# A masked-attention and gated-update graph kernel: the order of work in the second part of each batch and in the first batch, and two subtractions moved from GpSimd to VectorE

## The chip, the cores and the metric

The kernel runs on one core of a Trainium2 chip (trn2). The metric is the device time of one execution in microseconds; less is better. A program of this kind uses five engines that run side by side and meet through semaphores: TensorE (PE, with its weight loads as PEld), VectorE (DVE), ScalarE (ACT), GpSimd (POOL) and SyncE (SP), which here only starts DMAs.

## What is computed

For each of 8 batches with 1024 nodes and 256 features, two layers run. The first is attention over a 0/1 adjacency with 8 heads of 32 features, with a residual and a layer norm. The second sums the neighbours of each node, divides by their count, and updates the node through a gate:

```python
scores = einsum('bnhd,bmhd->bhnm', q, k) * scale        # q, k, v = x @ W + b
scores = where(adj == 0, -inf, scores);  attn = softmax(scores)
x = layernorm(einsum('bhnm,bmhd->bnhd', attn, v) @ Wo + bo + x) * gamma + beta
agg = (mask / (mask.sum(-1) + eps)) @ x                 # mask = (adj == label)
out = relu(agg @ Wd.T + bd)
r = sigmoid(out @ Wri.T + x @ Wrh.T + ...);  z = sigmoid(out @ Wzi.T + x @ Wzh.T + ...)
n = tanh(out @ Wni.T + r * (x @ Wnh.T) + ...)
out = layernorm((1 - z) * n + z * x) * gamma + beta
```

## The kernel before, in words

Work on batch b is software-pipelined with work on batch b + 1. The program is a list of steps (line 1499): a step for b = -1 that only prepares batch 0, then one step for each batch. A step has two parts.

**Phase A** (the `phase_a` functions, lines 344, 544, 872 and 1137) is the attention of batch b: transposed scores for 32 groups of 4 heads (L564 on PE), their exponential (ACT, L889), a minimum with the edge mask (DVE, L1147), and the product with the values (PE, L587). The projections of batch b + 1 to queries and keys (L490, L856, L1074) are spread through it; SP copies their high and low halves into the stacked operands `qst` and `kst` with small DMAs (`move_part`, L294, 12 for each part).

**Phase B** (the `phase_b` functions, lines 381, 657, 900 and 1163) holds two things that do not depend on each other. One is the 64 score tiles of batch b + 1, which find the row maxima and sums that its softmax will need. Each tile is two matmuls (PE, L463), a fused subtraction, minimum and reduction (DVE, L1186) and an exponential with a sum (ACT, L911). Two PSUM banks `SP` and two buffers `scores` link the three: PE may be two tiles ahead of DVE, and DVE two tiles ahead of ACT. Before the first of each group of row blocks DVE makes a `bias` from the adjacency (L1179). The other is the rest of batch b: the values of b + 1 (L506), the output projection (`attended`, L531), the residual and layer norm (`add_x`, `norm`: L1117 to L1134), the neighbour sums (`neighbours`, L652), `turn_x1` (transposes, L643), `Wd` (L742), the gate's six products for each of four quarters (`products`, L754), and ACT's and DVE's parts of the gate (`hidden`, `reset_gate`, `candidate`, `update_gate`; `reset`, `join`, `combine`). Each engine's order of both is written out by hand: calls of `score_tiles(count)` between calls of the other pieces. DVE and ACT also turn the next adjacency into `edge` (`edges`, L1253) and check it (`look_through`, L942).

The neighbour sums are made of bfloat16 products in three parts of x1: its upper half, what that leaves (`rest`, L1436) and what that leaves again (`x1c`, L1442). The two subtractions are done by GpSimd in `split_x1`, in halves e = 0 and 1, four instructions in all. After them GpSimd saves x1 (L1443). Later it scales the finished half batch (`finish`, L1416, L1418).

**The first step** (b = -1, `update` = 0) runs the same phase B without the pieces of a batch b. Six of eight projections come first, SP issues the parts of group 0 (24 DMAs), then the bias row and 12 late weights (`load_late`, L333), then the parts of group 1 (36 DMAs), and only then the adjacency from block 2 on (lines 385 to 404).

**The last step** (b = 7, `prepare` = 0) has no score tiles; its phase B is the tail of the kernel.

## Time and profile before

| what | value |
|---|---|
| time, median of 3 runs | 2004.66 us (2004.60 to 2005.19) |
| the profiled execution's own time | 2004.37 us |
| its span | 2002.7 us |
| busy in the span: PE, DVE, ACT, POOL | 1781.3, 1642.5, 1361.8, 234.2 us |
| granted TensorE clock, mean | 0.94 of full |

The span is cut by stage: 0 to 162.6 us is the first step, then come seven pairs of a phase A (about 95 us) and a phase B (about 136 us), and from 1893.5 us the tail. Since the stages repeat from batch to batch, one of them (batch 4's phase A from 1102.7 us and its phase B from 1197.7 us) stands for the rest. PE's busy time counts matmuls whose ends are modelled and overlap, so a busy PE is not one at its peak. Idle time is put down to what ended last before the next instruction.

### The profile page before, as it was taken

The numbers are of one execution on the slowest core, as the hardware profiler recorded it, in microseconds if no ns is written. First come the engines' busy times: TensorE is split into PE (matmuls) and PEld (weight loads), VectorE is DVE, ScalarE is ACT, GpSimd is POOL, SyncE is SP. The second block draws the span as 40 slices with busy tenths as digits, with TensorE's granted clock in tenths as the row PEclk, the third lists the DMA queues.
The fourth block names the chain that finished last, engine by engine and source line by source line (L and its number), as shares of the span: only waits on it lengthen the run. The fifth ranks groups of instructions, "written<-read, shape, count | busy, mean of one in ns | idle before, by whom it ended". The sixth has DMA issues, their size and how long they took to land. (4 is left out here: it accounts for less than half of the span.)

```text
span 2002.7 us, 21809 instructions
## 1 busy us (share of the span) xinstructions
PE 1781.3 (89%) x7373; PEld 834.2 (42%) x7373; DVE 1642.5 (82%) x2442; ACT 1361.8 (68%) x2005; POOL 234.2 (12%) x174
## 2 busy tenths in 40 slices
PE   5579998899988999889998999989998899988995
PEld 3233354334543354433543345433544335443342
DVE  3688988898878988889887988789888898879923
ACT  2587758766777758777587766877587765877611
POOL 0000020120210120120201202012101202012012
PEclk8557999999999999999999999989999999999997
DMA  6322342134312343124420344223431244201000
GB/s 181 106 92 80 90 127 95 41 94 98 128 53 82 92 106 110 37 86 94 127 90 17 108 94 126 73 81 79 101 121 43 71 105 121 95 22 49 16 22 22
DMA packets 70644, 169.03 MB, mean 84 GB/s; under 512 B 14129, under 2 KB 26482, under 8 KB 70514
## 3 DMA queue, kind: packets, MB, share of 16 engines
q1 hardware_dynamic: 66050, 150.83, 26.2%
q0 software_dynamic: 4480, 16.78, 2.2%
q8 instruction: 59, 0.97, 0.2%
q14 instruction: 55, 0.45, 0.1%
HBM read 99.89 MB, written 17.33 MB: 59 GB/s over the span
## 5 line engine op out<-in xcount | busy, mean ns | idle before, releaser
L911 ACT ACTIVATE scores<-scores,negmax 128x1024 f32<-128x1024 f32 x512 | 586.0, 1145 | 258.5 <-DVE negmax L1186 257.3
L1186 DVE CUSTOM_DVE_ANT_0 scores<-SP,bias 128x1024 f32<-128x1024 f32 x512 | 615.6, 1221 | 141.1 <-PE SP L463 102.7
L1147 DVE TENSOR_TENSOR ground<-ground,edge 128x1024 f32<-128x1024 f32 x512 | 621.2, 1266 | 46.2 <-ACT ground L889 45.3
L889 ACT ACTIVATE ground<-SP 128x1024 f32<-128x1024 f32 x512 | 496.8, 1026 | 209.8 <-PE SP L564 205.4
L463 PE MATMUL SP<-kst,qst 96*128 96x512 f32 x1024 | 443.8, 528 | 105.1 <-DVE negmax L1186 92.7
L564 PE MATMUL SP<-qst,kst 97*128 97x512 f32 x1024 | 369.7, 468 | 13.0 <-ACT ground L889 12.1
L463 PEld LDWEIGHTS SP<-kst,qst 96*128 96x128 f32 x1024 | 192.3, 206 | 307.7 <-DVE negmax L1186 193.2
L587 PE MATMUL GB<-ground,vals 128*32 128x512 f32 x2048 | 281.5, 623 | 15.7 <-DVE ground L1147 15.0
L564 PEld LDWEIGHTS SP<-qst,kst 97*128 97x128 f32 x1024 | 173.2, 197 | 251.3 <-ACT ground L889 200.6
L1406 POOL TENSOR_SCALAR small<-mv 128x4 f32<-128x4 f32 x16 | 9.7, 606 | 911.1 <-DVE mv L1087 911.1
L1428 POOL TENSOR_SCALAR small<-mv 128x4 f32<-128x4 f32 x16 | 4.1, 259 | 788.9 <-DVE mv L1126 788.9
L911 ACT ACTIVATION_READ_ACCUMULATOR scores<-scores,negmax 128x1 f32 x512 | 95.8, 187 | 0.0
L587 PEld LDWEIGHTS GB<-ground,vals 128*32 128x32 f32 x2048 | 41.0, 109 | 115.1 <-DVE ground L1147 66.2
L742 PE MATMUL GB<-ground,wd 128*128 128x512 f32 x128 | 71.0, 684 | 20.0 <-ACT ground L935 20.0
L490 PE MATMUL GB<-xT,w_q 128*128 128x512 f32 x128 | 65.5, 638 | 12.4 <-PEq L273 12.4
L754 PE MATMUL GB<-ground,w_ni 128*128 128x512 f32 x128 | 71.5, 687 | 0.0
L1220 DVE SCALAR_TENSOR_TENSOR ground<-ground 128x512 f32<-128x512 f32 x32 | 24.2, 758 | 52.7 <-ACT ground L966 52.7
L754 PE MATMUL GB<-ground,w_nh 128*128 128x512 f32 x128 | 60.9, 598 | 6.9 <-ACT ground L949 6.9
L652 PE MATMUL GB<-edge,x 128*128 128x512 bf16 x256 | 60.9, 381 | 4.4 <-DVE x L1134 4.4
L531 PE MATMUL GB<-w_o,turned 128*128 128x256 f32 x256 | 63.8, 392 | 0.0
L490 PE MATMUL GB<-xT,w_k 128*128 128x512 f32 x128 | 62.8, 616 | 0.0
L652 PE MATMUL GB<-edge,ground 128*128 128x512 bf16 x256 | 62.2, 381 | 0.0
(125 smaller groups left out, 1862.8 us busy)
## 6 DMA issues: line engine op xcount, KB each, us to landing
adj_n<-in_adj SPq DMA_DIRECT2D x64, 512.0 KB, 3.9
kst<-adj_t SPq DMA_DIRECT2D x128, 128.0 KB, 2.4
turned<-in_adjT SPq DMA_DIRECT2D x32, 512.0 KB, 3.8
qst<-scores SPq DMA_DIRECT2D x96, 128.0 KB, 2.4
xT<-in_xT SPq DMA_DIRECT2D x8, 1024.0 KB, 8.1
kst<-x1c SPq DMA_DIRECT2D x64, 128.0 KB, 2.4
qst<-final SPq DMA_DIRECT2D x128, 64.0 KB, 2.0
adj_t<-in_adjT SPq DMA_DIRECT2D x16, 512.0 KB, 4.5
```

The source lines that it names most:

```text
L463: last = pe.matmul(SP[r % 2][:, mh * HALF:(mh + 1) * HALF], qst[g][0:KROWS, h % GH, t * P:(t + 1) * P], kst[g][0:KROWS, h % GH, mh * HALF: ...
L490: last = pe.matmul(GB[bank][:, :], w0["qk"[k]][:, c, g * P:(g + 1) * P], xT[:, c, nh * HALF:(nh + 1) * HALF], start=(c == 0), stop=(c == D ...
L531: last = pe.matmul(GB[bank][:, t * D:(t + 1) * D], hT[i // 2][:, c, (2 * (i % 2) + t) * P:(2 * (i % 2) + t + 1) * P], w0["o"][:, c, :], st ...
L564: last = pe.matmul(SP[p % 2][:, e * HALF:(e + 1) * HALF], kst[g][0:SROW + 1, h, t * P:(t + 1) * P], qst[g][0:SROW + 1, h, nh * HALF:(nh + ...
L587: last = pe.matmul(GB[k % 2][h * HD:(h + 1) * HD, :], vals[:, tw, f:f + HD], probs[w % PSLOTS][:, h, :], start=(tw == 0), stop=(tw == NT - 1))
L652: mm = pe.matmul(GB[2 + dh][:, :], part if x == 2 else upper(part), edge[:, 4 * e + k, mh * HALF:(mh + 1) * HALF], start=(first and k == 0 ...
L742: last = pe.matmul(GB[2 + oh][:, :], wd[:, c, oh * P:(oh + 1) * P], aggT[mh][:, c, :], start=(c == 0), stop=(c == DC - 1))
L754: mm = pe.matmul(GB[bank][:, :], w1[w][:, c, o], v[:, c, :], start=(first and c == 0), stop=(last and c == DC - 1))
L889: act.activation(probs[q % PSLOTS][:, 2 * hp:2 * hp + 2, :], SP[p % 2][:, :].rearrange("p (h n) -> p h n", h=2), ACT.Exp).then_inc(s["prob ...
L911: act.activation(scores[u % SLOTS][:, :], scores[u % SLOTS][:, :], ACT.Exp, scale=-1.0, bias=negmax[:, h, t:t + 1], accum_out=rowsum[:, h, ...
L1147: dve.tensor_tensor(tile, tile, bc(edge[:, t, j % NH * HALF:(j % NH + 1) * HALF], [P, 2, HALF]), ALU.min).then_inc(s["prob_masked"], 1)
L1186: dve.tensor_tensor_reduce(out=scores[u % SLOTS][:, :], in0=SP[ring(u) % 2][:, :], in1=bias[t % BIAS_SLOTS][:, :], scale=-1.0, scalar=-NEG ...
```

## The change

It has four parts. (1) The two subtractions (`rest`, `x1c`) move from GpSimd's `split_x1` to DVE, as `second_part(e)` and `third_part(e)`. (2) PE's, DVE's and ACT's order of phase B is rewritten in smaller units: `neighbours`, `turn_x1`, `dense` (the product with `Wd`), each product of the gate and each step of `combine` are called one at a time. The work is the same. (3) The biases of row blocks 0 and 1 are made at the end of phase A. (4) The first step has an order of its own: keys first, only 256 query columns ahead of the first tile, the adjacency blocks before the late weights, and values and projections between the score tiles.

```diff
 # SyncE, first step
-                for k in "qkv":
+                for k in "qk":
...
+                for i in range(2):
+                    sp.dma_start(adj_n[i][:, :], ...)
+                sp.dma_start(w0["v"][:, :, :], ...)
...
+                def first_loads():
+                    move_part(0, 1)
+                    move_part(0, 0, slice(0, FIRST_QUERIES), "stack_first")
+                    move_part(0, 0, slice(FIRST_QUERIES, N))
+                    load_adj(0, 2)
+                    move_part(1, 0, slice(0, HALF))
+                    move_part(1, 0, slice(HALF, N))
+                    move_part(1, 1)
+                    load_adj(0, 3)
+                    load_adjT(0, 0)
+                    load_adj(0, 4)
+                    load_setup()
...
+                    load_adj(0, 7)
+                    load_late()
 # TensorE, first step
+                def first_tiles():
+                    for i in range(4):
+                        project(0, i)
+                    score_tiles(1)
+                    for i in range(4, 8):
+                        project(0, i)
+                        score_tiles(1)
+                    pe.wait_ge(s["wv_in"], 16)
+                    for i in range(4):
+                        values(0, i)
+                        score_tiles(1)
+                    score_tiles(27)
...
 # TensorE, phase B: waits go with the units, which are called singly
+                def neighbours(mh, dh, e, x):
...
+                    if mh == 0 and x == 1:
+                        pe.wait_ge(s["rest_made"], up("rest_made", e + 1))
+                    if mh == 0 and x == 2:
+                        pe.wait_ge(s["x1c_made"], up("x1c_made", e + 1))
...
+                    values(n, 1)
+                    values(n, 2)
+                    score_tiles(2)
+                    values(n, 3)
+                    neighbours(0, 1, 0, 0)
+                    score_tiles(2)
+                    neighbours(0, 1, 1, 0)
+                    neighbours(0, 0, 0, 0)
+                    score_tiles(1)
...
+                    dense(0, 0)
+                    score_tiles(2)
+                    reset_x(0)
+                    score_tiles(1)
+                    dense(0, 1)
+                    score_tiles(2)
+                    hidden(0)
+                    reset_out(0)
+                    new_out(0)
+                    score_tiles(1)
+                    update_x(0)
+                    update_out(0)
...
+                    turn_x1(1, 0)
+                    turn_x1(1, 1)
+                    score_tiles(1)
+                    dense(1, 0)
+                    finish_first()
+                    score_tiles(2)
+                    dense(1, 1)
...
 # VectorE
+                def second_part(e):
+                    half = slice(4 * e, 4 * e + 4)
+                    dve.wait_ge(s["normed"], up("normed", 4 * (e + 1)))
...
+                    dve.tensor_tensor(rest[:, half, :], x1[:, half, :], upper(x1[:, half, :]), ALU.subtract)
+                def third_part(e):
...
+                    dve.tensor_tensor(x1c[:, half, :], rest[:, half, :], upper(rest[:, half, :]), ALU.subtract)
...
+                            if more_to_come and q >= QUARTERS * NT - 2 * BIAS_AHEAD and q % 2 == 1:
+                                make_bias((q - QUARTERS * NT) // 2 + BIAS_AHEAD)
...
+                    score_tiles(1)
+                    add_x(1)
+                    normalise(3)
+                    score_tiles(2)
+                    add_x(2)
+                    add_x(3)
+                    norm(0)
+                    second_part(0)
+                    score_tiles(2)
+                    norm(1)
+                    third_part(0)
+                    second_part(1)
+                    third_part(1)
+                    score_tiles(9)
+                    agg_in(0, 0)
...
+                    score_tiles(2)
+                    finish_norm(before, (0, 1))
+                    score_tiles(4)
+                    reset(2)
 # GpSimd, split_x1
-                        pool.tensor_tensor(rest[:, half, :], x1[:, half, :], upper(x1[:, half, :]), ALU.subtract)
...
-                        pool.tensor_tensor(x1c[:, half, :], rest[:, half, :], upper(rest[:, half, :]), ALU.subtract)
+                    pool.wait_ge(s["normed"], up("normed", NT))
```

## Rows read from the trace of the kernel before

**Rows 1.** Windows by stage: length, each engine's busy us (instructions), clock, DMA share, GB/s

```profile
79.00:162.60 83.60, 60.80 (x105) 25.80 (x104) 73.14 (x130) 70.86 (x121) 0.00 (x0) 0.50 0.18 63
1102.70:1197.70 95.00, 92.33 (x492) 36.97 (x494) 88.67 (x93) 65.45 (x76) 10.96 (x7) 0.96 0.36 101
1197.70:1251.10 53.40, 50.21 (x226) 28.58 (x220) 46.01 (x87) 35.58 (x59) 11.64 (x9) 1.00 0.43 126
1251.10:1283.40 32.30, 31.30 (x90) 16.07 (x89) 25.77 (x42) 25.51 (x45) 0.00 (x0) 1.00 0.28 103
1283.40:1334.10 50.70, 41.49 (x112) 19.91 (x110) 39.91 (x76) 39.08 (x68) 7.20 (x5) 0.93 0.07 22
1893.50:2002.70 109.20, 79.71 (x271) 37.36 (x267) 36.73 (x76) 16.67 (x24) 24.61 (x19) 0.90 0.07 22
```

**Rows 2.** Who waited for whom, 36 to 80 us: us, times, longest

```profile
DVE bias L1179 <- DMA adj_n<-in_adj: 13.2, 1, 13.2
```

**Rows 3.** Timeline of SP in the first step: start, us, queue, line, operation

```profile
20.31 7.60 SPq L294 DMA_DIRECT2D qst<-scores  x12
...
68.98 1.08 SPq L321 DMA_DIRECT2D adj_n<-in_adj  x2
```

**Rows 4.** DMA issues of the page: operation, KB each, median us from issue to landing

```profile
kst<-x1c SPq DMA_DIRECT2D x64, 128.0 KB, 2.4
```

**Rows 5.** Timeline of DVE in the first step: tiles 8 (behind the bias) and 12

```profile
72.56 0.69 DVE L1179 TENSOR_SCALAR bias<-adj_n 128x1024 bf16<-128x1024 int32 x1 [13.24 <-DMA adj_n<-in_adj]
...
79.02 1.22 DVE L1186 CUSTOM_DVE_ANT_0 scores<-SP,bias 128x1024 f32<-128x1024 f32 x1 [0.70 <-PE SP L463]
```

**Rows 6.** Groups of instructions, 1197.7 to 1334.1 us: busy, mean ns | idle before

```profile
L1186 DVE CUSTOM_DVE_ANT_0 scores<-SP,bias 128x1024 f32<-128x1024 f32 x64 | 77.0, 1221 | 16.9 <-PE SP L463 12.4 <-ACT scores L911 2.4 <-issue 1.7
...
L1436 POOL TENSOR_TENSOR ground<-x 128x1024 f32<-128x1024 f32 x2 | 4.2, 2084 | 1.2 <-DVE x L1134 1.2
L1442 POOL TENSOR_TENSOR x1c<-ground 128x1024 bf16<-128x1024 f32 x2 | 3.7, 1889 | 0.0
...
L1220 DVE SCALAR_TENSOR_TENSOR ground<-ground 128x512 f32<-128x512 f32 x4 | 2.8, 690 | 4.9 <-ACT ground L966 4.9
```

**Rows 7.** DVE's mask, same shape and input types, in phase A: ns min/median/max

```profile
L1147 DVE TENSOR_TENSOR ground<-ground,edge x64: 1173/1216/3392, 1102.7 to 1195.8; 128x1024 f32<-128x1024 f32 x64
```

**Rows 8.** Timeline of DVE and POOL at the two norms

```profile
1209.27 1.35 DVE L1134 TENSOR_SCALAR x<-x,mv,rstd 128x256 f32<-128x256 f32 x4
...
1210.84 1.89 POOL L1436 TENSOR_TENSOR ground<-x 128x1024 f32<-128x1024 f32 x1
...
1211.68 2.17 DVE L1134 TENSOR_SCALAR x<-x,mv,rstd 128x256 f32<-128x256 f32 x4
```

**Rows 9.** Timeline of DVE at both ends of phase B: first and last of 64 tiles

```profile
1197.75 1.23 DVE L1186 CUSTOM_DVE_ANT_0 scores<-SP,bias 128x1024 f32<-128x1024 f32 x1
...
1200.34 0.69 DVE L1107 TENSOR_TENSOR turned<-GB,recip 128x512 f32<-128x512 f32 x1 [1.36 <-PE GB L587]
...
1332.82 1.22 DVE L1186 CUSTOM_DVE_ANT_0 scores<-SP,bias 128x1024 f32<-128x1024 f32 x1
```

**Rows 10.** Timeline of PE: neighbour sums, two products with a tile between, a wait

```profile
1213.11 1.90 PE L652 MATMUL GB<-edge,x 128*128 128x512 bf16 x8
...
1261.13 1.88 PE L754 MATMUL GB<-ground,w_ri 128*128 128x512 f32 x4
...
1263.31 1.88 PE L754 MATMUL GB<-ground,w_ni 128*128 128x512 f32 x4
...
1287.38 3.68 PE L742 MATMUL GB<-ground,wd 128*128 128x512 f32 x4 [2.78 <-ACT ground L935]
```

**Rows 11.** Timeline of DVE and POOL in the tail, 1962.5 to 1966.5 us

```profile
1962.86 2.84 DVE L1220 SCALAR_TENSOR_TENSOR ground<-ground 128x512 f32<-128x512 f32 x1 [2.58 <-ACT ground L966]
...
1962.79 2.36 POOL L1418 TENSOR_TENSOR final<-final,row_b 128x1024 f32<-128x1024 f32 x1
```

**Rows 12.** Every bias of the run: ns min/median/max

```profile
L1179 DVE TENSOR_SCALAR bias<-adj_n x64: 677/686/695, 27.2 to 1772.9; 128x1024 bf16<-128x1024 int32 x64
```

More of the change, by code:

```diff
@@ L58 @@
 ALL_01 = N // 4
-N_CONST = 5
-N_LATE = 12
+N_CONST = 4
+N_SETUP = 5
+N_LATE = 7
 PAIRS = QUARTERS * NT * 2
@@ L655, in neighbours, with dense @@
                         mm.then_inc(s["agg_ps"], 1)
+                def dense(mh, oh):
+                    if not attend:
+                        return
+                    if mh == 0:
+                        pe.wait_ge(s["agg_sb"], up("agg_sb", 3 + oh))
+                    else:
+                        pe.wait_ge(s["x1T_sb"], up("x1T_sb", 3 + oh))
+                    for c in range(DC):
+                        last = pe.matmul(GB[2 + oh][:, :], wd[:, c, oh * P:(oh + 1) * P],
+                                         aggT[mh][:, c, :], start=(c == 0), stop=(c == DC - 1))
+                    last.then_inc(s["wd_ps"], 1)
@@ new lines, in products, with reset_x @@
+                def products(q, bank, w, v, first, last):
+                    o = slice(q % 2 * P, (q % 2 + 1) * P)
+                    for c in range(DC):
+                        mm = pe.matmul(GB[bank][:, :], w1[w][:, c, o], v[:, c, :], start=(first and c == 0),
+                                       stop=(last and c == DC - 1))
+                    return mm
+                def reset_x(q):
+                    if update:
+                        mh = q // 2
+                        pe.wait_ge(s["x1T_sb"], up("x1T_sb", 2 * (mh + 1)))
+                        if mh == 1:
+                            pe.wait_ge(s["out_sb"], up("out_sb", 3))
+                        if q > 0:
+                            pe.wait_ge(s["rt_made"], up("rt_made", q))
+                        if attend and not before and q == 0:
+                            pe.wait_ge(s["late_in"], 16 * N_LATE)
+                        products(q, R_BANK[mh], "rh", x1Ts[mh], True, False)
@@ L700, in phase_b @@
+                    neighbours(0, 1, 1, 1)
+                    neighbours(0, 1, 1, 2)
+                    turn_x1(0, 0)
+                    score_tiles(1)
+                    turn_x1(0, 1)
                     score_tiles(2)
[L701 to L704 removed]
+                    neighbours(1, 0, 0, 0)
+                    neighbours(1, 0, 1, 0)
@@ L1271, in set_up @@
                             dve.tensor_scalar(wd[:, c, :], wd[:, c, :], gamma0[:, c:c + 1], None, ALU.mult).then_inc(s["setup_made"], 1)
-                    if not update:
-                        for i in range(6):
-                            low_part(n, i)
-                    score_tiles(1)
-                    if attend:
-                        normalise(QUARTERS - 1)
-                    add_x(1)
-                    score_tiles(2)
-                    add_x(2)
-                    add_x(3)
@@ new lines, in phase_b @@
+                    score_tiles(2)
+                    agg_in(0, 1)
+                    score_tiles(9)
+                    agg_in(1, 0)
+                    score_tiles(4)
+                    agg_in(1, 1)
+                    score_tiles(3)
+                    edges(0)
+                    score_tiles(1)
+                    edges(1)
+                    score_tiles(1)
+                    reset(0)
+                    join(0)
+                    edges(2)
+                    score_tiles(3)
@@ new lines, in phase_b @@
+                    difference(0)
+                    gated(0)
+                    score_tiles(2)
+                    combine(0)
+                    score_tiles(1)
+                    reset(1)
+                    score_tiles(1)
+                    join(1)
+                    edges(3)
+                    score_tiles(2)
+                    difference(1)
+                    edges(4)
+                    gated(1)
+                    score_tiles(1)
+                    combine(1)
+                    score_tiles(1)
@@ new lines, in phase_b @@
+                    edges(5)
+                    finish_stats(before, (0, 1))
+                    score_tiles(2)
+                    finish_norm(before, (0, 1))
+                    score_tiles(4)
+                    reset(2)
+                    edges(6)
+                    score_tiles(2)
+                    round_shift(0)
+                    shift_out(0)
+                    edges(7)
+                    score_tiles(1)
+                    join(2)
+                    score_tiles(2)
+                    difference(2)
```

643 lines of the change are left out of this document (334 added, 309 removed).

## The prediction

> **What bounds the kernel now.** I read the windows by stage first [rows 1]. The first step takes 162.6 us. Then come seven pairs of phase A and phase B, of which one of each is shown, and the tail of 109 us. In phase A DVE is busy 88.7 of 95.0 us, so it is the bound. In phase B, 136.4 us from 1197.7 to 1334.1, no engine fills the time: DVE is busy 46.0 + 25.8 + 39.9 = 111.7 us, ACT 100.2 and PE 123.0, which overstates PE, since its matmuls' ends are modelled and overlap. So phase B is three engines of nearly equal load that wait for each other; 24.7 us of it is DVE's idle time, 7.4 in the front (up to 1251.1, neighbour sums) and 17.3 in the back (gate). The groups of that stretch [rows 6] say what the waits are: DVE's score tiles wait 12.4 us for PE and 2.4 for ACT, and DVE's `reset` waits 4.9 us for ACT's gate. In the first step the waits [rows 2] show 13.2 us for one adjacency block, and the timeline of SP says why the first is so long: that load is issued only at 68.98, behind all the small copies [rows 3].
>
> **The first step.** Its start does not move: the first tile needs 24 small copies before and after, and 12 of them take SP 7.60 us [rows 3]. The next gate is the last of the 72 copies, which the tiles of group 1 (from tile 12 on) need. Now SP issues 72 copies and one load: 6 x 7.60 + 0.4 = 46.0 us from 20.31, so the last is out at 66.3. Such a copy lands 2.4 us later [rows 4], and a tile's matmuls at half clock (0.50 in the window, [rows 1]) with the hand-over to DVE are an estimated 1.4 us: tile 12 starts on DVE at 70.1. Before it started at 79.02 [rows 5]. The tiles 8 to 11, late before because their bias came at 72.56, fit in ahead, since block 2 is now loaded at about 43. Gain 8.9 us. Loading Wv behind xT may give up to 1 us, not counted. From tile 12 on the same 83.6 us of work remains, with DVE busy for 73.1 of it and PE at half clock; the late loads are hidden by 30 us of tiles. I take 0 there, with 3 us either way. **First step: -9.**
>
> **The two subtractions.** GpSimd takes 2.08 and 1.89 us for them [rows 6]. On DVE the nearest row is the mask, with the same 128x1024 float32 output, one float32 and one bfloat16 input: median 1.22 us [rows 7]. Bounds: 1.17 (its minimum) and 3.39 (its maximum, beside GpSimd). I take 1.22: four of them add 4.9 us to DVE in each phase B. Two things come back: the second norm took 2.17 us where the first, with GpSimd's subtraction not yet running, took 1.35 [rows 8], so 0.8; and the bias of block 1 (0.69, [rows 12]) leaves phase B. The bias of block 0 was hidden under the wait for PE's first tile and saves nothing. In phase A the two biases stand where PE's output projection is late anyway; I price them at 0, and at 1.4 us a batch if that cover is gone, as DVE is the bound there. Net load in the front +3.4 us.
>
> **The front of phase B.** I laid the new order out by hand from these durations, from DVE's first tile on. `add_x(1)` now fills the 1.36 us before `normalise` [rows 9], but the wait comes back two pieces later, since PE delivers the output projection when it did before. Then DVE does norm, three subtractions in a row and no tile for 4.9 us; PE, two tiles ahead at most, stops behind its seventh tile with 23 of 24 neighbour blocks of four to go, 0.9 us each by [rows 10] (eight in 1.90 us). From there both need some 32 us. Counted from the first tile [rows 9], tile 8 starts at 25.4 us in my layout (22.9 in the trace) and tile 28 at 56.5 (54.4): +2.1 us, the 3.4 less 1.3 of waits that the later blocks hide.
>
> **The back of phase B.** A product of the gate with one tile takes PE 1263.31 - 1261.13 = 2.18 us [rows 10], while a tile takes DVE 1.2 [rows 6]. Before, PE went through 12 products at one tile each (DVE waiting), and later stood still: 2.78 us for ACT's copy of the turned x1 [rows 10], with the clock then at half for a while (0.93 in that window, [rows 1]). In the new order three products run together with the wait of `reset(0)` (2.2 us idle in my layout), the other resets are called after ACT is done, the turns come one tile earlier than `dense(1, 0)` (1.2 us of idle PE in place of 2.8), and `finish_norm` is followed by four tiles. Laid out: tile 42 at 87.3 (86.4), tile 45 at 96.2 (96.9), tile 50 at 106.3 (111.0), the last at 131.8 (135.1, [rows 9]). So the 17.3 us of DVE's idle time fall to 11.8: -5.5. With the front, -3.4 a batch. A layout by hand leaves out small latencies and clock dips, which only lengthen it; I take **-2.5 a batch**, and seven phases B give -17.5.
>
> **The tail.** Without tiles the units stand bare. The subtractions are faster on DVE (-0.5), but `hidden(0)` now waits 1.1 us for ACT's `out_block` with no product between, and `turn_x1`, `dense` and the copies chain up for 0.5: **+1.**
>
> **Sum.** -9 - 17.5 + 1 = -25.5 us against the profiled execution's 2004.37, so 1978.9; the median, 2004.66, stands 0.3 above. Forecast 1979.
>
> **A rule against it.** The tail shows a `reset` of 2.84 us that otherwise takes 0.69, beside GpSimd's scaling [rows 11, 6], and one mask of 3.39 us [rows 7]. So DVE can be held for the length of a GpSimd instruction. The Trainium skill, "SBUF — State Buffer", section "Who interferes with whom", says that DVE instructions with two SBUF inputs, or in a two-port mode, and GpSimd's that read SBUF exclude each other for a whole instruction. By that rule the four subtractions are safe, GpSimd having nothing long left to do beside them, and the trace agrees in that the norm was stretched.
>
> **Rivals.** (a) *Slower: the front loses and the back wins nothing.* DVE becomes the bound of phase B: its load rises by 3.4 us, all of it on the path, less the 0.8 that the order of DVE's last pieces ahead of phase A may hide: +2.6 x 7 = 18.2, with -9 and +1 that is 2014.9. It decides once the back gives under about 1 us, for the total is zero at +1.1 a batch. For it: the front is at 46.0 busy of 53.4 before anything is added. Against: 17.3 us idle in the back. 0.11. (b) *Only the first step gains*, phase B staying as long: 2004.7 - 8 = 1996.7. 0.17, and a third of that is nearer than 0.2% to no change. (c) *Held by GpSimd.* The bias of block 7 now comes one tile after `finish_norm`, so just when GpSimd's scaling of 2.4 us begins [rows 11]; none of the 64 biases was ever stretched [rows 12]. Held for up to 2.4 us in six batches: +14, which leaves 1993 to 1995. By the Trainium skill's rule above it would be so, as a bias can run in a two-port mode. 0.10; two tiles of slack are there against it. (d) *The back gains double*: idle time from 17.3 to 8 us, -7 a batch, 1948. 0.10. (e) *The first step gains nothing*, for instance because its tiles are held by half clock from the start and all copies finish before they matter: 1988. 0.05. My forecast keeps 0.47, with 1965 to 1994 as its own range.
>
> **Range and chances.** What a measurement here can tell from no change is 0.2%, 4 us: 2000.7 and 2008.7. Faster: 0.47 + 0.11 of (b) + (c) + (d) + (e) = 0.83. Same: 0.06 of (b). Slower: 0.11. The range leaves out (a), half of (d) and the edges of (b): 1952 to 2001.
>
> **What would show each step.** First step: tile 12 on DVE near 70 us, and the step's end near 154 instead of 162.6; wrong if that is over 158. Subtractions: four DVE instructions of 1.2 us, none over 1.5, and norms of 1.35 us both times. Phase B: 134 us or less from first to last tile, with DVE busy 114 to 115; DVE's idle time in the back down by 4 to 6 us, and tile 28 at 56 to 57. If phase B is 138 us or more, (a) holds. Bias 7 over 1 us shows (c). Tail: 108 to 111 us. The forecast is wrong if phase B stays within 1 us of 136.3, or if phase A grows by more than 1 us.

## The result and the profile after

The changed kernel takes 1993.67 us (median of five runs, 1987.9 to 1995.27) against 2004.66: ratio 0.9943, 95% interval 0.9927 to 0.9958. It is faster by 11 us, where 25.5 us were forecast; the sign was right, and the time lies within the range. Its profiled execution took 1993.62 us of its own time, span 1992.1.

The windows by stage, as [rows 1] has them of before (columns: stretch, its length, busy time and instructions of PE, PEld, DVE, ACT and POOL, granted clock, DMA share, GB/s):

```profile
37.20:69.10 31.90, 25.03 (x73) 15.11 (x72) 18.46 (x30) 18.31 (x31) 0.00 (x0) 0.87 0.66 161
69.10:159.60 90.50, 63.53 (x117) 29.17 (x117) 73.35 (x130) 71.15 (x121) 0.00 (x0) 0.50 0.29 97
1092.00:1188.90 96.90, 94.43 (x494) 37.73 (x497) 89.12 (x93) 66.30 (x77) 10.98 (x7) 0.95 0.35 97
1189.00:1246.70 57.70, 51.79 (x227) 28.76 (x220) 49.95 (x91) 36.25 (x61) 3.58 (x5) 0.97 0.38 112
1246.70:1321.50 74.80, 68.61 (x199) 34.99 (x198) 65.93 (x115) 64.00 (x109) 7.16 (x5) 1.00 0.19 64
1876.60:1992.10 115.50, 84.28 (x277) 38.52 (x275) 39.49 (x81) 16.33 (x24) 17.17 (x15) 0.87 0.06 21
```

They are: the first tiles; the first step from tile 12 on; one phase A; the front of one phase B (to tile 28); its back; the tail. To add up, a finer cut is needed. This table is made from the starts of DVE's score tiles and masks in the four profiled executions that matter (the last stage ends with the start of the last instruction, some 3 us before the span's end):

| us | before | after | subtractions back on GpSimd (e4) | e11 |
|---|---|---|---|---|
| first step, to its last tile | 160.5 | 157.5 | 155.0 | 148.0 |
| eight phases A, first to last mask | 732.7 | 749.3 | 742.9 | 739.4 |
| seven phases B, first to last tile | 943.6 | 919.6 | 873.7 | 873.7 |
| from tile to mask and mask to tile | 55.5 | 50.3 | 50.0 | 50.0 |
| tail, from the last mask | 107.0 | 112.3 | 113.0 | 108.8 |
| sum | 1999.3 | 1989.0 | 1934.6 | 1919.9 |

So of after against before: first step -3.0, phases B -24.0, hand-overs (from phase to phase) -5.2, phases A +16.6, tail +5.3; sum -10.3. Forecast were -9, -17.5, 0, 0 and +1. Three of these terms want an explanation, and the third column shows a fourth thing that the sum alone hides: with the subtractions left on GpSimd, and all else as in the change, the kernel gains 63 us and not 11.

Each column is one execution, and a stage can differ by some us between two of them with the same instructions: the first step, the same in after, e1, e3, e4, e5, e6 and e9, takes 157.5, 158.1, 157.5, 155.0, 156.3, 157.2 and 155.1 us to its last tile. The phases B in which the clock is full agree within 0.1 us (e4, e7, e11).

**First step.** Tile 12 starts at 69.14, forecast was 70.1, before 79.02 [rows 5]. The lead is then lost: from tile 12 to the last tile it is 88.3 us now and 81.5 before. DVE's groups in that stretch, after and then before:

```profile
L1359 DVE CUSTOM_DVE_ANT_0 scores<-SP,bias 128x1024 f32<-128x1024 f32 x52 | 62.2, 1222 | 16.5 <-PE SP L504 9.1 <-ACT scores L1053 7.2
```

```profile
L1186 DVE CUSTOM_DVE_ANT_0 scores<-SP,bias 128x1024 f32<-128x1024 f32 x52 | 62.1, 1222 | 10.3 <-ACT scores L911 5.1 <-PE SP L463 5.0
```

The same 52 tiles at the same 1.22 us, but 16.5 us of idle time ahead of them instead of 10.3: 4.1 us more are put down to PE and 2.1 to ACT. Where the waits for ACT come from is in DVE's timeline, then ACT's, three tiles behind an `edges`:

```profile
78.07 1.23 DVE L1359 CUSTOM_DVE_ANT_0 scores<-SP,bias 128x1024 f32<-128x1024 f32 x1 [0.27 <-PE SP L504]
79.22 0.08 DVE L1359 DVE_READ_ACCUMULATOR2_ANT negmax<- 128x1 f32 x1
80.33 1.22 DVE L1359 CUSTOM_DVE_ANT_0 scores<-SP,bias 128x1024 f32<-128x1024 f32 x1 [1.03 <-ACT scores L1053]
...
76.68 1.15 ACT L1053 ACTIVATE scores<-scores,negmax 128x1024 f32<-128x1024 f32 x1 [1.23 <-DVE negmax L1359]
...
77.83 1.13 ACT L1084 ACTIVATE adj_t<-adj_t,minus_half 128x1024 int32<-128x1024 int32 x1
...
78.96 1.13 ACT L1053 ACTIVATE scores<-scores,negmax 128x1024 f32<-128x1024 f32 x1
```

There are two score buffers, so DVE's tile at 80.33 needs the exponential of two tiles before, which ends at 80.09. It is late by ACT's `look_through` (L1084, 1.13 us) at 77.83. In the same round DVE had its own extra work, `edges` and a bias, three tiles earlier, when ACT had to wait 1.23 us for it. So each round pays for both, one after the other.

The waits for PE have a source of their own. Twelve set-up products, which ran ahead of tile 12 in before, stand behind tile 36 in the new first step. PE in before, then PE and DVE in after:

```profile
51.77 1.03 PE L676 MATMUL GB<-w_o,cols 128*128 128x256 f32 x4
52.64 0.95 PE L681 MATMUL GB<-beta,wd 128*128 128x1 f32 x8
...
106.37 1.91 PE L810 MATMUL GB<-w_o,cols 128*128 128x256 f32 x4
108.07 1.71 PE L815 MATMUL GB<-beta,wd 128*128 128x1 f32 x8
...
110.88 1.23 DVE L1359 CUSTOM_DVE_ANT_0 scores<-SP,bias 128x1024 f32<-128x1024 f32 x1 [2.33 <-PE SP L504]
```

They take nearly twice as long there, at half clock, and the tile behind them waits 2.33 us.

**Front of phase B.** PE's timeline, then DVE's:

```profile
1206.64 1.03 PE L713 MATMUL GB<-edge,x 128*128 128x512 bf16 x4
1207.32 0.81 PE L504 MATMUL SP<-kst,qst 96*128 96x512 f32 x2
1211.45 1.11 PE L504 MATMUL SP<-kst,qst 96*128 96x512 f32 x2 [3.32 <-DVE negmax L1359]
1212.36 1.08 PE L713 MATMUL GB<-edge,x 128*128 128x512 bf16 x2
...
1205.35 1.37 DVE L1282 TENSOR_SCALAR x<-x,mv,rstd 128x256 f32<-128x256 f32 x4
1206.64 1.22 DVE L1311 TENSOR_TENSOR x1c<-ground 128x1024 bf16<-128x1024 f32 x1
1207.78 1.22 DVE L1302 TENSOR_TENSOR ground<-x 128x1024 f32<-128x1024 f32 x1
1209.03 1.23 DVE L1311 TENSOR_TENSOR x1c<-ground 128x1024 bf16<-128x1024 f32 x1
1210.17 1.22 DVE L1359 CUSTOM_DVE_ANT_0 scores<-SP,bias 128x1024 f32<-128x1024 f32 x1
```

The subtractions have the forecast duration, 1.22 us, and the norm is no longer stretched [rows 8]. But while DVE does one norm and three subtractions PE has no free buffer for 3.32 us, and behind that its matmuls are slow: two bfloat16 products take 1.08 us at 1212.36 where four took 1.03 at 1206.64. The granted clock from 1211.0 to 1216.0 is 0.66, and it is 1.00 in the 21 us ahead of 1210. In all seven phases B a stretch at half clock of 3.4 us (five times) or 6.8 us (twice) follows at this place; before had none here. It had others in its back instead, one of 3.4 us in the first phase B and two in each of the other six, which are gone in after. What these were worth no run separates from the new order.

**Rival (c), the held bias,** did occur. The bias of block 7 took 1.93 us in all seven phases B with tiles; the other 57 took 0.69, as all 64 did before [rows 12]. The line's durations, minimum, median and maximum:

```profile
L1292 DVE TENSOR_SCALAR bias<-adj_n x64: 676/686/1942, 22.8 to 1758.6; 128x1024 bf16<-128x1024 int32 x64
```

Its timeline in one of them, DVE and then GpSimd:

```profile
1291.38 1.94 DVE L1292 TENSOR_SCALAR bias<-adj_n 128x1024 bf16<-128x1024 int32 x1
...
1290.40 2.36 POOL L1625 TENSOR_TENSOR final<-final,row_g 128x1024 f32<-128x1024 f32 x1 [3.12 <-DVE final L1243]
```

### The profile page after: what moved, and what is told of

It reads as the page before. It is cut to its first block and busy times, and to the rows that moved or that the text cites. A ratio compares the mean times of both kernels' runs of the same rounds, so it can differ in the third digit from the quotient of the medians.

```text
span 1992.1 us, 21909 instructions
## 1 busy us (share of the span) xinstructions
PE 1793.9 (90%) x7373; PEld 844.1 (42%) x7373; DVE 1674.7 (84%) x2474; ACT 1363.0 (68%) x2005; POOL 169.0 (8%) x142
## 5 line engine op out<-in xcount | busy, mean ns | idle before, releaser
L504 PE MATMUL SP<-kst,qst 96*128 96x512 f32 x1024 | 436.0, 523 | 96.1 <-DVE negmax L1359 80.0
L605 PE MATMUL SP<-qst,kst 97*128 97x512 f32 x1024 | 386.7, 487 | 3.8 <-ACT ground L1031 1.4
L628 PE MATMUL GB<-ground,vals 128*32 128x512 f32 x2048 | 288.3, 637 | 12.4 <-DVE ground L1323 12.1
L605 PEld LDWEIGHTS SP<-qst,kst 97*128 97x128 f32 x1024 | 182.8, 207 | 255.4 <-ACT ground L1031 198.5
L713 PE MATMUL GB<-edge,x 128*128 128x512 bf16 x256 | 75.0, 441 | 3.7 <-DVE x L1282 3.7
L726 PE MATMUL GB<-ground,wd 128*128 128x512 f32 x128 | 61.1, 599 | 6.6 <-ACT ground L1077 6.6
L713 PE MATMUL GB<-edge,x1c 128*128 128x512 bf16 x256 | 64.6, 381 | 0.0
L733 PE MATMUL GB<-ground,w_ri 128*128 128x512 f32 x128 | 60.9, 598 | 2.9 <-ACT ground L1091 2.7
L547 PE MATMUL GB<-w_v,xT 128*128 128x256 f32 x256 | 61.5, 388 | 1.0 <-ACT vals L1063 1.0
```

The lines of the kernel that those rows point to most:

```text
L504: last = pe.matmul(SP[r % 2][:, mh * HALF:(mh + 1) * HALF], qst[g][0:KROWS, h % GH, t * P:(t + 1) * P], kst[g][0:KROWS, h % GH, mh * HALF: ...
L547: last = pe.matmul(GB[i % 2][:, t * D:(t + 1) * D], xT[:, c, (2 * i + t) * P:(2 * i + t + 1) * P], w0["v"][:, c, :], start=(c == 0), stop= ...
L605: last = pe.matmul(SP[p % 2][:, e * HALF:(e + 1) * HALF], kst[g][0:SROW + 1, h, t * P:(t + 1) * P], qst[g][0:SROW + 1, h, nh * HALF:(nh + ...
L628: last = pe.matmul(GB[k % 2][h * HD:(h + 1) * HD, :], vals[:, tw, f:f + HD], probs[w % PSLOTS][:, h, :], start=(tw == 0), stop=(tw == NT - 1))
L713: mm = pe.matmul(GB[2 + dh][:, :], part if x == 2 else upper(part), edge[:, 4 * e + k, mh * HALF:(mh + 1) * HALF], start=(first and k == 0 ...
L726: last = pe.matmul(GB[2 + oh][:, :], wd[:, c, oh * P:(oh + 1) * P], aggT[mh][:, c, :], start=(c == 0), stop=(c == DC - 1))
```

## The experiments

Times are medians; ratios are to the kernel before, run on the same chip. The stage figures are of the profiled executions.

### e1: biases 0 and 1 back in phase B

```diff
-BIAS_AHEAD = 2
+BIAS_AHEAD = 0
```

> Undoes one part: the biases of blocks 0 and 1 are made in phase B again. In the changed kernel the eight phases A take 16.6 us more than before in all, which I had priced at 0. Theory C (clock): phase A is longer because its first half-clock stretch is 10.2 us instead of 6.8, so the two biases (about 1.4 us of VectorE in a phase) are hidden as forecast: phase A stays at 94 to 96 us, phase B grows by 0 to 0.7 us, total 1994 to 1999. Theory D (VectorE's load): the biases are the cost, phase A goes back to 93.0 us (-1.4 to -2.4 in each of seven), and the total is 1984 to 1990.

1996.73 us, ratio 0.9959 (0.9946 to 0.9972). The phases A still take 93.9 to 95.6 us (mean of the six full ones 94.6; after 95.2, before 93.1), and phases B grow by 0.9 us each. Phases with half clock at the same places differ by 0.2 us: 94.2 with the biases in phase B and 94.4 with them in phase A where one stretch follows 17 us in, 95.6 and 95.8 where two follow. Theory D falls: the biases are a small part of what lengthens phase A. The total differs from after's by less than the two intervals, so of this part it can only be said that it costs nothing and brings at most a few us.

### e2: ACT's adjacency pieces beside DVE's, first step alone

```diff
-                        score_tiles(8)
+                        score_tiles(11)
                         for i in range(NT):
                             look_through(i)
-                            score_tiles((4, 4, 4, 8, 4, 4, 4, 15)[i])
+                            score_tiles((4, 4, 8, 4, 4, 4, 4, 12)[i])
```

> First step alone: ScalarE's eight pieces that read an adjacency block (1.13 us each) are called three tiles later, so that each stands beside VectorE's next `edges` and bias instead of one tile behind the last. Theory P (place in the chain of two buffers): in the changed kernel each of them makes VectorE wait about 0.8 us three tiles after its own `edges`; now both engines are busy with extra work at the same time. The first step's last tile comes 4 to 6 us earlier (157.5 to 151.5 - 153.5), total 1988 to 1990. Rival H (half clock): TensorE at 0.50 sets the pace from tile 12 on, the last tile stays within 1 us of 157.5, and the total stays at 1993 to 1994.

1981.67 us, ratio 0.9888 (0.9872 to 0.9905). The last tile starts at 149.5 instead of 157.5. DVE's group from tile 12 on, in a stretch whose clock is 0.50 throughout as before:

```profile
L1359 DVE CUSTOM_DVE_ANT_0 scores<-SP,bias 128x1024 f32<-128x1024 f32 x52 | 61.7, 1222 | 9.7 <-PE SP L504 6.9 <-ACT scores L1053 2.4 <-issue 0.3
```

The idle time put down to ACT falls from 7.2 to 2.4 us. Theory P holds, and rival H falls: from tile 12 to the last tile it is 80.9 us at half clock, and 88.3 in after. The gain is larger than expected, 8.0 us against after and 5.5 against e4, whose first step is that of after. ACT's eight calls are the same; only their place by three tiles is new. The total is 6 us below the 1988 to 1990 that were expected. The rest of its 12 us goes with the clock: the first phase A takes 92.6 us in place of 94.2, and two phases B have no half-clock stretch.

### e3: a filler at the end of phase B

```diff
                     score_tiles(2)
+                    if prepare:
+                        pe.wait_ge(s["nh_sb"], up("nh_sb", 4))
+                        products(3, 3, "nh", x1Ts[1], True, True)
                     turn_shift(1)
```

> Adds work that changes nothing: TensorE repeats the product of `hidden(3)` (1.9 us, result not read) in the 3.2 us that it stands idle between the last score tile and `turn_shift(1)`. Theory C (clock): this idle time is what makes the half-clock stretch at the start of phase A 10.2 us long instead of 6.8; with the filler it is 6.8 or less, phase A takes 93 to 94 us in place of 94.4 to 95.8, total 1980 to 1988. Rival D (VectorE's load in phase A): nothing moves, 1993 to 1994, or up to 1 us a batch more if the filler delays the first transposed scores.

1990.45 us, ratio 0.9924 (0.9895 to 0.9952). The half-clock stretch at the start of phase A is 6.8 us long in every batch, where it was 10.2: so far the theory is right. But the phases A hardly shorten (mean 95.1 after 95.2), and the total, whose four runs lie between 1984.65 and 1996.04, is not clear of after's and above the 1980 to 1988 that were expected. One phase of this run took 94.0 and another 95.3 with the same work:

```profile
391.80:485.80 94.00, 91.30 (x484) 36.18 (x483) 87.44 (x92) 66.42 (x77) 10.96 (x7) 0.96 0.35 99
856.60:951.90 95.30, 92.62 (x484) 36.70 (x483) 87.56 (x92) 66.42 (x77) 10.96 (x7) 0.95 0.35 97
```

What sets them apart is a second stretch at half clock in the longer one, 30.8 us after its first mask. This led to e9.

### e4: the four subtractions back on GpSimd

```diff
 # VectorE, phase B
                     norm(0)
-                    second_part(0)
                     score_tiles(2)
                     norm(1)
-                    third_part(0)
-                    second_part(1)
-                    third_part(1)
                     score_tiles(9)
 # GpSimd, split_x1, the lines of before
+                        pool.tensor_tensor(rest[:, half, :], x1[:, half, :], upper(x1[:, half, :]), ALU.subtract).then_inc(s["rest_made"], 1)
...
+                        pool.tensor_tensor(x1c[:, half, :], rest[:, half, :], upper(rest[:, half, :]), ALU.subtract).then_inc(s["x1c_made"], 1)
```

> Undoes one part: the four subtractions go back to GpSimd, everything else stays in the new order. Theory F (front bound by VectorE): 4.9 us of VectorE's work in each phase B go, 0.8 comes back in the second norm; tile 28 starts 2 to 3 us earlier in each phase B (57.4 - 59.0 to 55 - 56), the half-clock dip behind tile 7 goes, the back keeps its pace: total 1976 to 1986. Rival W (waits): the new order of TensorE wants the third part of the first half four blocks after the first piece, and GpSimd delivers it some 4 us later than VectorE did; TensorE waits for it, tile 28 stays at 57 or later, and the total is 1993 to 2002.

1940.99 us, ratio 0.9687 (0.9671 to 0.9703): 53 us faster than after. The front and the back of one phase B, to be read against the fourth and fifth row of after (whose fifth reaches 1.3 us further; to the last tile's start after's back takes 73.5 us):

```profile
1157.60:1209.00 51.40, 50.02 (x227) 28.34 (x220) 44.87 (x88) 36.09 (x61) 11.51 (x9) 1.00 0.41 122
1209.00:1282.40 73.40, 68.38 (x199) 35.03 (x198) 64.61 (x114) 62.90 (x107) 7.18 (x5) 1.00 0.19 66
```

The front takes 51.4 us instead of 57.7, the back the same 73.4, with the same DVE work in it. The clock is 1.00 in all seven phases B. DVE's norms keep 0.41 us each in them, though GpSimd works again: in the new order two score tiles stand between the norms, where before had one, and GpSimd has finished. So the 0.8 us "back" of my prediction belonged to the order, not to this part. In the tail, with no tiles between, one norm is stretched to 1.98 us. Rival W falls: PE doesn't wait for GpSimd's parts. Theory F had the direction and not the size: tile 28 starts at 51.4 and not at 55 to 56, and the total is 35 us below the 1976 to 1986 that were expected. Of the difference from after, about 46 us are in the phases B. Another 6.4 in phases A and 2.5 in the first step are at places that this edit doesn't touch.

### e5: a filler in the front

```diff
                     neighbours(0, 1, 0, 0)
-                    score_tiles(2)
+                    score_tiles(1)
+                    if prepare:
+                        for i in range(3):
+                            for k in range(4):
+                                pe.matmul(GB[2][:, :], upper(x1[:, k, 0:P]), edge[:, k, 0:HALF], start=(k == 0), stop=(k == 3))
+                    score_tiles(1)
```

> Adds work that changes nothing: in each phase B with tiles TensorE runs three blocks of four bfloat16 products (0.95 us each at full clock, result overwritten) in the 3.3 us that it stands idle behind tile 6 while VectorE does the second norm and three subtractions. The run with the subtractions on GpSimd was 53 us faster; their 4.9 us on VectorE explain 34 of these over seven phases. Theory C: the remaining 1.5 to 3 us per phase come from the half-clock stretch (3.4 or 6.8 us) that follows this idle time; with the filler the stretch is gone, tile 28 starts at 55.5 to 56.5 instead of 57.4 to 59.0, total 1980 to 1986. Rival Q (queueing): the remaining time is TensorE having fallen behind its blocks; the filler cannot help, tile 28 stays at 57.4 or later, total 1993 or more.

1978.72 us, ratio 0.9873 (0.9856 to 0.9889): 15 us faster than after, with 84 products more and nothing taken away; 12 us of it are in the phases B.

```profile
1178.70:1234.90 56.20, 52.88 (x239) 29.43 (x232) 49.65 (x91) 36.07 (x61) 3.59 (x5) 1.00 0.39 112
```

No phase B has a half-clock stretch any more, and they take 129.6 us on the mean: 1.8 less than after (131.4) and 4.8 more than e4 (124.8). Theory C holds, rival Q falls. That is the whole price of the subtractions in a phase B: 4 x 1.22 = 4.9 us of DVE's time, and the clock, 1.8 us. PE shows the first part as two stops in after's front, 1.54 us behind the first norm and subtraction and 3.32 us behind the second norm; e4 has neither.

### e6: a tile between the subtractions

```diff
                     norm(1)
+                    score_tiles(1)
                     third_part(0)
+                    score_tiles(1)
                     second_part(1)
+                    score_tiles(1)
                     third_part(1)
-                    score_tiles(9)
+                    score_tiles(6)
```

> Keeps the subtractions on VectorE but puts one score tile between each of the last three instead of running them in a row. Theory C: TensorE is never more than 2 us without a free buffer, so the half-clock stretch goes, and only VectorE's 4.9 us stay: tile 28 at 55 to 56 (57.4 to 59.0 in the changed kernel, 51.4 with GpSimd), phase B 128 to 129.5 us, total 1975 to 1984. Rival V (VectorE's load alone): the order is worth nothing, tile 28 at 57 or later, total 1991 to 1995.

1980.31 us, ratio 0.9874 (0.9858 to 0.9891). Tile 28 is at 55.7 in one phase B and at 56.8 to 57.2 in the other six; there the half-clock stretch has moved to 28 us after the first tile. The total is in the expected 1975 to 1984, but tile 28 and the phases B (130.3 us on the mean, 128 to 129.5 expected) are not. PE's longest stop in the front is 1.54 us, as theory C wanted, and a stop of 1.39 us at 25 us is followed by half clock in six of the seven phases all the same. The place of the subtractions alone is worth 7.5 us in the phases B and 13 us in all; why the rest comes elsewhere is open.

### e7: subtractions on GpSimd, and the first step and tail mended

```diff
 # TensorE, first step: the set-up products, which stood in one block behind tile 36
-                    score_tiles(27)
+                    score_tiles(23)
...
+                        if c == 0:
+                            score_tiles(1)
...
+                    score_tiles(1)
...
+                        if oh == 0:
+                            score_tiles(1)
...
 # last step alone
+                    if not prepare:
+                        reset_out(3)
                     new_out(3)
...
```

with e2's and e4's edits.

> Subtractions on GpSimd (1941.0 measured), ScalarE's adjacency pieces three tiles later in the first step (1981.7 against 1993.7 measured), TensorE's set-up products of the first step, which stand in one block of 4.5 us at tile 36 and let VectorE idle for 2.3 us, split over four tiles, and in the last step alone `reset_out(3)` ahead of `new_out(3)`. If the terms add: 1941 - 8 (first step) - 1 to -2 (products split) - 1 to -2 (tail) = 1929 to 1932. If the first step's gain was partly the clock's luck: 1933 to 1937.

1932.48 us, ratio 0.9641 (0.9625 to 0.9658). From tile 12 to the last tile of the first step it is 79.9 us (80.9 in e2), the tail is 1.2 us shorter than in e4. The total is 0.5 us above the 1929 to 1932 of terms that add.

### e8: the subtractions on DVE in the old order

```diff
 # VectorE, phase B of the kernel before; GpSimd's two loops are gone
                     norm(0)
+                    second_part(0)
                     score_tiles(1)
...
                     norm(1)
+                    third_part(0)
+                    second_part(1)
+                    third_part(1)
                     score_tiles(9)
```

> One part alone, in the kernel before: the four subtractions go from GpSimd to VectorE, at the places they have in the changed kernel (one behind the first norm, three behind the second); order, biases and first step stay old. Theory: the part costs 6 to 7 us per phase B in either order, so this is slower than before by 35 to 55 us, 2040 to 2060. Rival: in the old order TensorE comes to its neighbour blocks later and VectorE's 4.9 us lie partly beside waits that are there anyway (7.4 us in the front), so it costs 2 to 4 us per phase: 2018 to 2033. A second rival, that the old order itself gained from VectorE being free of GpSimd's stretching: 2005 or less.

2043.7 us, ratio 1.0193 (1.0176 to 1.021). The seven phases B take 985.3 us, 6.0 more each; tile 28 is at 59.9 to 61.0, against 54.4. The theory holds: this part alone makes the kernel 39 us slower, and in the new order it costs 53 (about 42 and 46 of them in the phases B).

### e9: a filler in phase A

```diff
+                        if before and q == NT + LAG:
+                            pe.wait_ge(s["counts_sb"], up("counts_sb", 1))
+                            for i in range(2):
+                                for k in range(4):
+                                    pe.matmul(GB[3][:, :], edge[:, k, 0:P], edge[:, k, 0:HALF], start=(k == 0), stop=(k == 3))
                         attend_values(q - LAG)
```

> The changed kernel with work that changes nothing in phase A: where TensorE stands idle some 2 us (27 to 29.5 us after the first mask, in every batch), it runs two blocks of four bfloat16 products (0.95 us each). In six of the profiled phases A of this change and its variants that took 95.3 to 95.8 us, a half-clock stretch of 3.4 us begins 29.8 to 30.9 us after the first mask; those without it took 94.0 to 94.7. Theory C (clock): the stretch goes and with it 1.0 us in such a phase: no phase A over 94.8 us, their mean down from 95.2 to 94.4, total 1988 to 1991. Rival N (the stretch and the lost time only come together by chance, or the delay is at the filler's own place): phases A stay at 94.4 to 95.8, or grow by the filler, total 1993 to 1998.

1982.18 us, ratio 0.9891 (0.9874 to 0.9907). The same 3.4 us of a phase A, after and then e9:

```profile
1355.00:1358.40 3.40, 3.40 (x12) 1.25 (x12) 3.40 (x4) 0.37 (x2) 0.00 (x0) 0.50 0.72 222
```

```profile
1345.70:1349.10 3.40, 3.40 (x22) 1.25 (x22) 3.40 (x4) 1.62 (x3) 0.00 (x0) 1.00 0.71 228
```

The late stretch, which five of after's eight phases A have, is gone in all eight, none of them is over 94.7 us, and their mean falls from 95.2 to 94.4. Theory C holds, rival N falls. The total, below the 1988 to 1991 that were expected, gains more than this. The seven phases A with the filler are 4.9 us shorter in all. Batch 0's phase A, which has no filler, is 3.0 us shorter, the first step 2.4 and the phases B 2.2, so most of the 11.5 us is not at the filler's place.

### e10 to e12: towards the best order

e10 is e7 with, in the last step alone, `neighbours(0, 0, 0, 0)` ahead of `neighbours(0, 1, 1, 0)` and `dense(0, 1)` ahead of `reset_x(0)`:

> The best so far (1932.5) with two more orders in the last step alone: the second block of the neighbour sums is one that needs only the first half of the norms, and dense(0, 1) runs ahead of reset_x(0). Theory T: in the tail the idle 2.1 us of TensorE between its first and second block go to 1.2 us and the half-clock stretch of 6.8 us behind it goes, which gives 1.8 us; the wait of `hidden(0)` for ScalarE's copy goes for 1.1 us. Tail (last mask to last instruction) 111.8 to 108.5 - 109.5 us, total 1929 to 1930. Rival: the stretch stays, since the idle time ahead of the first block remains, and the tail is 110.5 or more: total 1931 to 1932.

1928.63 us, ratio 0.9629 (0.9613 to 0.9645); tail 108.8 us. PE's first blocks in the tail, after and then e10:

```profile
1887.80 1.86 PE L713 MATMUL GB<-edge,x 128*128 128x512 bf16 x4 [3.15 <-DVE x L1282]
1890.26 2.32 PE L713 MATMUL GB<-edge,x 128*128 128x512 bf16 x5 [0.60 <-DVE x L1282]
```

```profile
1825.98 1.89 PE L713 MATMUL GB<-edge,x 128*128 128x512 bf16 x8 [3.15 <-DVE x L1296]
1829.12 1.90 PE L713 MATMUL GB<-edge,x 128*128 128x512 bf16 x8 [1.26 <-DVE x L1296]
```

In e10 eight matmuls take 1.89 us where after needs 1.86 for four: the half-clock stretch of 6.8 us at this place is gone, and the clock is 1.00 over the first 38 us of the tail (0.91 in after and in e7). Theory T holds.

e11 is e10 with the fillers of e3 and e9:

> e10_tail with both fillers, in phase A and at the end of phase B. With the subtractions on GpSimd phases A took 93.9 to 94.6 us, and only one profiled batch has the late half-clock stretch. If theory C holds there as well: phases A at 93.5 to 94.2, total 1924 to 1928. If the fillers only delay TensorE's own queue: 1929 to 1934.

1924.7 us, ratio 0.9604 (0.9588 to 0.962). The total is as expected. Five full phases A take 94.0 us, within the 93.5 to 94.2 that were expected, and one 94.6. None has a late half-clock stretch.

e12 is e11 with the bias of block 7 made ahead of `finish_norm`:

```diff
-                                if not update or t >= BIAS_AHEAD:
+                                if not update or BIAS_AHEAD <= t < NT - 1:
                                     make_bias(t)
...
+                    if prepare:
+                        make_bias(NT - 1)
                     finish_norm(before, (0, 1))
```

> e11_all (1924.7) with one move: the bias of block 7 is made on VectorE just ahead of `finish_norm` instead of one tile behind it. In the changed kernel and in e11_all this bias took 1.93 us in all seven phases B with tiles, 0.69 everywhere else, and it begins about 1 us after GpSimd's scaling of 2.36 us has begun. Theory G (held by GpSimd): it takes 0.69 us at the new place in all seven, phase B falls from 124.8 to 123.6 us, total 1915.5 to 1917.5. Rival 1 (hidden anyway): the bias takes 0.69 but VectorE waits for TensorE at the next tile instead, total 1922 to 1925. Rival 2: the score tile that now stands there is held in its place, phase B stays at 124.8, total 1924 to 1925.

1923.76 us, ratio 0.9601 (0.9585 to 0.9617), the same as e11.

```profile
L1314 DVE TENSOR_SCALAR bias<-adj_n x64: 674/686/690, 22.2 to 1690.3; 128x1024 bf16<-128x1024 int32 x64
```

And DVE's timeline behind `finish_norm` in e12:

```profile
1243.04 1.22 DVE L1381 CUSTOM_DVE_ANT_0 scores<-SP,bias 128x1024 f32<-128x1024 f32 x1
1244.18 0.08 DVE L1381 DVE_READ_ACCUMULATOR2_ANT negmax<- 128x1 f32 x1
1246.09 1.23 DVE L1381 CUSTOM_DVE_ANT_0 scores<-SP,bias 128x1024 f32<-128x1024 f32 x1 [1.83 <-PE SP L504]
```

The bias is 0.69 us everywhere (the longest of the 64 took 0.690), so it was GpSimd that held it. But phase B stays at 124.8 us: tile 48 starts 1.4 us earlier, and tile 49 waits 1.83 us for PE and starts when it did. Rival 1 holds, in e11's order. The score tile that now stands beside the scaling keeps its 1.22 us.

## Why the prediction was right and wrong

The sum was 15.2 us too hopeful, -25.5 against -10.3. The phases A came out 16.6 us worse than forecast, the first step 6.0 and the tail 4.3; the phases B came out 6.5 us better and the hand-overs 5.2. The steps that failed are the term of 0 for phase A, the term of 0 behind tile 12, and the stop of PE in the front of phase B, to which no price was given.

**First step, -9 forecast, -3.0 measured.** The step "tile 12 on DVE at 70.1 instead of 79.02" was right (69.1). The step that failed is "From tile 12 on the same 83.6 us of work remains ... I take 0 there". The work there was not the same, since the twelve set-up products had come behind tile 12, and I compared loads and not places. It cost 6.8 us (88.3 against 81.5). Moving ACT's calls by three tiles takes this stretch to 80.9 us (e2), and splitting PE's set-up products to 79.9 (e7). By the prediction's own mark, the step's end over 158 us, it was wrong: it ended at 159.6.

**The subtractions.** Their duration was right (1.22 us forecast and measured), and so was DVE's added time (e5 against e4, 4.8 us a phase). The step failed at "PE ... stops behind its seventh tile": I saw this stop and gave it no price. It brings a stretch at half clock worth 1.8 us a phase, as e5 shows by filling it. And the 0.8 us credited for the norm belongs to the order (e4). So the term is 6.6 us a phase (e4), not 4.1. All 32 subtractions took 1.21 to 1.23 us, and no norm was stretched, as the marks wanted.

**Order of phase B.** My layout, -3.4 a phase, is what was measured (943.6 to 919.6 us over seven, where one took 135.1 before [rows 9]), but by luck: two errors of 2.5 us cancel. Without the subtractions it would have said 3.4 + 4.1 = 7.5 us of gain, and e4 measures 10.0; the subtractions then cost 6.6 and not 4.1. The discount to -2.5 did not come true either, and the hand-overs, which I left at 0, gave 5.2 us in all. Of the marks that I had set, tile 28 at 56 to 57 (57.4 to 59.0) was missed by the clock's share (55.9 to 56.6 in e5), and the back gained 7.1 us instead of 5.5 (80.6 to 73.5). DVE's idle time in it fell from 17.3 to 8.9 us, not to 11.8.

**Phase A, 0 forecast, +16.6 measured.** This is the largest miss, and the prediction's own mark for being wrong (phase A longer by more than 1 us) was met: the full phases grew by 2.1. I had priced only the two biases there, at 0. What the runs account for is this:

- 4.1 us are no loss: the first mask starts 0.59 us nearer to phase B's last tile in seven batches, which the hand-overs give back.
- 1.4 us are the biases, 0.2 a phase by e1 where the half clock has the same places.
- 3.1 us are in batch 0's phase A (91.1 to 94.2). In e9, whose program is the same up to there, it took 91.2, so this is not a fixed cost of the change.
- 4.9 us go with the late half-clock stretches, which e9's filler removes in the other seven.

Some 3 us are left, under 0.5 a phase, and open. In e12, three full phases without a second stretch take 93.3 to 93.4 us and three with one at 16.5 us take 94.4 to 94.7. The length of the first stretch is not the cause (e3). What stays open too is why the same instructions meet the low clock at different places from batch to batch, and why e8's phases A all took 93.1, three of them with a stretch 28 us in. The Trainium skill, "TensorE: Matmul & The Clock Gate", section "🔬 Part 1: The HAM clock gate (the "warmup" mystery)", says that the chip watches TensorE's activity by a count of its own that runs free of the program, so that the place where the clock changes can differ between runs of a kernel; it says this of a kernel's start. It would fit the phases of 94.0 and 95.3 us in e3, but no run here shows it.

**Tail, +1 forecast, +5.3 measured.** I had the waits of `hidden(0)` and nothing of PE's order of blocks. With the second block needing the second half of the norms and `reset_out(3)` near the end, three moves give 4.2 us back (e4 113.0, e7 111.8, e10 108.8). The term of -0.5 for the subtractions was about right: the tail is 0.7 us shorter with them on DVE than in e4, and 1.2 us shorter in e8 than in before.

**The rivals.** (a) did not occur as a whole, but its half, "the front loses", did: the front is 3.0 to 4.6 us longer and only the back pays for it. (b), (d) and (e) did not. (c) had the right mechanism in all seven phases at a price of 1.24 us, not 2.4, and e12 shows that in e11's order its cost on the path is nothing. That the measured total lies in (c)'s 1993 to 1995, and near (b)'s 1996.7, is chance: neither the held bias nor a phase B of the old length made it. The rule of the Trainium skill named in the prediction ("SBUF — State Buffer", "Who interferes with whom") says that such a bias, in a two-port mode, and GpSimd's instruction exclude each other; the trace agrees, 1.93 us against 0.69. It told nothing of the price on the path, for which PE's wait had to be seen.

What the sum hid: I costed the change as one thing. Costed apart, from the same rows, the subtractions were a loss of 4 us a phase in a stretch where DVE was busy 46.0 of 53.4 us [rows 1], while GpSimd was busy for 3.6 us of 57.7 in the changed kernel's front. The other three parts, with the subtractions left where they were, are worth 63 us; all four together 11.

## What to carry to other kernels

Price each part of a change by itself, and ask of each which engine it loads in which stage; a good part can hide a bad one. Where two engines take turns over two buffers, it matters as much where the extra work of each stands as how much it is: put the one's beside the other's. In a kernel like this one, count a stop of PE twice, once for its length and once for the clock behind it; where the stop can't be closed, products whose result is thrown away can be worth their place, as in e5 and e9. In e11 they gave 4 us, and in e3 nothing that is clear of the spread. And before a gain is put down to an edit, look whether the time went at the edit's place.

## What was not expected of the hardware

Added matmuls made the kernel faster: twelve bfloat16 products in each of seven phases B took 12 us off these phases (e5), and eight in each of seven phases A took 4.9 us off those (e9). The granted clock behind them went from 0.50 to 1.00. The same stop of PE is followed by half clock in one batch and not in another: 1.39 us in e6, with it in six phases B and without it in the first. And a DVE instruction of int32 to bfloat16 with one SBUF input was held by GpSimd's scaling from 0.69 to 1.93 us in all of seven batches, while a score tile, which reads PSUM and SBUF, ran beside the same instruction at its 1.22.
